# Layer 1's cross attention keys and values made inside the preceding self attention, and layer 0's feed forward with its first layers ahead of the routing

## The diff under test

A new object `Soon` holds the weights, keys, values and gates of l1x; it is loaded by `l0_ffn`, filled by `l1_attn` and read by `cross_attn16`, which for l1x is now called with `fresh=True, spread=True` and makes neither keys, values nor gates. Layer 0's feed forward is unrolled, its first layers no longer wait for the routing, and its loops' copy of the weights is gone. In `l1_attn` the 18 matmuls of `keep_busy` are replaced by key projections, the memsets move from VectorE to GpSimd, the output bias is added to x once, and the key and value projections are placed in the loops; gating is on GpSimd, the spreading DMAs are issued from SyncE.

```diff
 # l0_ffn, TensorE
-                        pe.wait_ge(sem["h_ready"], 2 * e + half + 1)
+                        if e >= 2:
+                            pe.wait_ge(sem["h_ready"], 2 * (e - 2) + half + 1)
...
+                first_layer(0)
+                for e in range(NEX):
+                    if e + 1 < NEX:
+                        first_layer(e + 1)
+                    second_layer(e)
 # l0_ffn, ScalarE
+                act.preload_act_table(ACT.Exp)
+                activate(0)
                 act.wait_ge(sem["gap_ready"], 1)
                 act.activation(t.exp[:], t.gap[:], ACT.Exp).then_inc(sem["exp_ready"], 1)
-                act.activation(relu[0:1, 0, 0:1], t.exp[0:1, 0, :], ACT.Copy).then_inc(sem["h_ready"], 2)
...
+                for e in range(1, NEX):
+                    activate(e)
 # l0_ffn, SyncE
+                for e in range(NEX):
+                    if e == SLOTS:
+                        net.soon.load(sp)
 # l1_attn, SyncE
+                for n in range(GROUPS):
+                    sp.wait_ge(sem["k_ready"], 2 * KC * (n + 1))
...
+                        sp.dma_start(net.tiles.kt[to:to + D, j // Q, 2 * n:2 * n + 2], soon.kd[j * D:(j + 1) * D, slot:slot + 2]).then_inc(soon.kt_spread[n], 16)
 # l1_attn, TensorE
-                keep_busy(pe, net, 18)
+                def project_keys(u):                  # 2 matmuls of 128x361
...
+                def project_values(b, i):             # i=0: 4 matmuls of 128x256, i=1: 2
...
+                pe.wait_ge(soon.keys_loaded, 32)
+                for u in range(4):
+                    project_keys(u)
+                for b in range(B):
+                    turn_x(b)
+                    if b % 2 == 1:
+                        project_keys(4 + b // 2)
...
-                        pe.wait_ge(sem["wt_ready"], 2 * (b - 1) + pair + 1)      # cosines
+                        pe.wait_ge(sem["cos_read"], 2 * (b - 1) + pair + 1)
...
+                for n in range(B + 3):
+                    if n < B:
+                        cosines(n, 0)
+                        project_keys(AHEAD + n)
+                    if 1 <= n <= B:
+                        weigh(n - 1)
+                    if n >= 3:
+                        project(n - 3)
+                    if n < B:
+                        cosines(n, 1)
+                    if 1 <= n <= B:
+                        project_values(n - 1, 0)
+                    if 2 <= n <= B + 1:
+                        back(n - 2)
+                    if n + 2 < B:
+                        turn_qk(n + 2)
+                    if 1 <= n <= B:
+                        project_values(n - 1, 1)
+                    if 2 <= n <= B + 1:
+                        turn_y(n - 2)
 # l1_attn, ScalarE, between the Square and the Exp of a batch's first half
+                    if pair == 0:
+                        copy_keys(AHEAD + b)
 # l1_attn, VectorE
+                def values(b, i):                     # adds bv, PSUM to soon.v1
...
-                    dve.tensor_tensor(delta[:, b % 2], summed[0:S, 1, E:2 * E], bo[:], ALU.add).then_inc(sem["out_done"], 1)
-                    dve.drain()
-                    dve.tensor_tensor(net.x[:, b, :], net.x[:, b, :], delta[:, b % 2], ALU.add)
+                    dve.tensor_tensor(net.x[:, b, :], net.x[:, b, :], summed[0:S, 1, E:2 * E], ALU.add).then_inc(sem["out_done"], 1)
 # front
-    cross_attn16(net, "l1x", biases=True, gate=True)
+        cross_attn16(net, "l1x", biases=True, fresh=True, spread=True)
```

More of the change, by code:

```diff
@@ L202, in __init__, with sb, load, rows_of @@
         self.v1 = ctx.enter_context(net.nc.sbuf_tensor(name + "_v1", [CH, B, NCH, 16 * 17 + 32 - 17], F32))
+class Soon:
+    KEYS = [(b, m) for b in range(B) for m in range(KC)]
+    V_PARTS = ((0, 2), (2, NCH))
+    SLOTS = 4
+    WIDTH = 16 * 17 + 32 - 17
+    def __init__(self, net, ctx):
+        def sb(name, shape):
+            return ctx.enter_context(net.nc.sbuf_tensor("soon_" + name, shape, F32))
+        self.net = net
+        self.wk, self.wv = sb("wk", [P, KC, E]), sb("wv", [P, KC, E])
+        self.bk, self.bv = sb("bk", [P, KC]), sb("bv", [P, E])
+        self.energy, self.gates = sb("energy", [CH, B * NCH, 8]), sb("gates", [CH, B * NCH])
+        self.kd = sb("kd", [P, self.SLOTS, KC, PADKV])
+        self.v1 = sb("v1", [CH, B, NCH, self.WIDTH])
+        self.keys_loaded, self.values_loaded, self.energy_loaded = (net.nc.alloc_semaphore(name=f"soon_{n}_loaded") for n in ("keys", "values", "energy"))
+        self.kt_spread = [net.nc.alloc_semaphore(name=f"soon_kt{n}_spread") for n in range(B // 2)]
+    def load(self, sp):
+        dram = self.net.dram
+        sp.dma_start(self.wk[:], dram["l1x_wk"]).then_inc(self.keys_loaded, 16)
+        sp.dma_start(self.bk[:], dram["l1x_bk"]).then_inc(self.keys_loaded, 16)
+        sp.dma_start(self.wv[:], dram["l1x_wv"]).then_inc(self.values_loaded, 16)
+        sp.dma_start(self.bv[:], dram["l1x_bv"].partition_broadcast(P)).then_inc(self.values_loaded, 16)
+        sp.dma_start(self.energy[:], dram["energy"]).then_inc(self.energy_loaded, 16)
+    def rows_of(self, c):
+        return CH if c < NCH - 1 else LAST
+    def heads(self, b, c):
+        return self.v1[0:self.rows_of(c), b, c, 0:16 * 17].rearrange("s (h w) -> s h w", w=17)[:, :, 0:16]
 def store(net):
@@ L554, in cross_attn16 @@
     COLS = HALF * S
-    GROUPS = ((0, 2), (2, 4), (4, B))
+    GROUPS = tuple((b, b + 2) for b in range(0, B, 2)) if spread else ((0, 2), (2, 4), (4, B))
     ctxt = None if fresh else net.context.tile
@@ L568, in cross_attn16 @@
         if biases:
[L569 to L573, removed]
+            bq = sb("bq", [P, KC])
+        if rope:
+            bk, bv = sb("bk", [P, KC]), sb("bv", [P, KC])
         if rope:
@@ L587, in cross_attn16 @@
         q2 = sb("q2", [P, 2, S])
-        v1 = net.given.v1 if fresh else sb("v1", [CH, B, NCH, H * W + V - W])
+        v1 = net.soon.v1 if spread else net.given.v1 if fresh else sb("v1", [CH, B, NCH, H * W + V - W])
         mx = sb("mx", [S, 2, P])
@@ L603, in cross_attn16 @@
         unit_free = [sem[f"unit{i}_free"] for i in range(4)]
-        kt_spread = [sem[f"kt{i}_spread"] for i in range(len(GROUPS))]
+        kt_spread = net.soon.kt_spread if spread else [sem[f"kt{i}_spread"] for i in range(len(GROUPS))]
         q_spread = [sem[f"q{i}_spread"] for i in range(2)]
-        kt_pool = [sem[f"kt{i}_pool"] for i in range(len(GROUPS))]
+        kt_pool = [sem[f"kt{i}_pool"] for i in range(3)]
         q_pool = [sem[f"q{i}_pool"] for i in range(2)]
         t_psum = (sem["t_even"], sem["t_odd"])
-        v_free = sem["v_taken" if gate else "v_ready"]
+        v_free = sem["v_ready"]
         wide = net.wide
@@ L832, in _ @@
                         project(("x", a, 0))
-                    pe.wait_ge(sem["wq_loaded"], 16)
+                    pe.wait_ge(sem["wq_loaded"], 32 if biases else 16)
                     for half in range(2):
@@ L976, in _ @@
                     pool.memset(ones[:], 1.0)
[L977 to L981, removed]
+                if not spread:
+                    if fresh:
+                        pool.memset(kt[:, :, 0:2], -1.0)
+                    else:
+                        pool.memset(kd[:, :, :, SKV:PADKV], 0.0)
+                    pool.drain().then_inc(sem["kt_clear"], 1)
                 pool.memset(mx[:], 0.0)
@@ L990, in _ @@
                     pool.drain().then_inc(sem["q4_clear"], 1)
+                if fresh and not spread:
                     for pair in range(1, B // 2):
@@ L1099, in values @@
                     for c in range(NCH):
[L1100 to L1103, removed]
+                        last = dve.tensor_copy(values_of(b, c), values_psum(b, c))
                     last.then_inc(v_free, 1)
@@ L1536, in load_expert @@
                     sp.dma_start(w2[:, slot], dram["l0f_w2"][e]).then_inc(w_loaded[slot], 16)
[L1538 to L1543, removed]
+                for e in range(NEX):
+                    if e == SLOTS:
+                        net.soon.load(sp)
+                    if e >= SLOTS:
+                        sp.wait_ge(sem["y_psum"], (e - SLOTS + 1) * B)
+                    load_expert(e, e % SLOTS)
             @block.tensor
@@ L1568, in first_layer, with second_layer @@
                         for k in range(KC):
-                            last = pe.matmul(wide[:, (2 * slot + half) % 4, 0:HALF], w1[:, slot, k, :],
+                            last = pe.matmul(wide[:, (2 * e + half) % 4, 0:HALF], w1[:, e % SLOTS, k, :],
                                              xt[:, k, half * HALF:(half + 1) * HALF], start=k == 0, stop=k == KC - 1)
                         last.then_inc(sem["h_psum"], 1)
[L1573 to L1583, removed]
+                def second_layer(e):
+                    for b in range(B):
+                        n = e * B + b
+                        if b % HALF_B == 0:
+                            pe.wait_ge(sem["h_ready"], 2 * e + b // HALF_B + 1)
```

(213 more changed lines are left out.)

153 lines of the change are left out of this document (72 added, 81 removed).

## What the kernel has to compute

```python
# layer 0, feed forward: 8 experts and a shared one, squared relu
prob = trunc(combine(softmax(top_k(xf @ Wr, 2))))
out  = sq_relu(xf @ Ws1) @ Ws2 + sum_e prob[:, e] * (sq_relu(xf @ W1[e]) @ W2[e])
# layer 1, self attention: 16 heads of 16, on unit vectors
dot    = einsum('bhqd,bhkd->bhqk', Q/|Q|, K/|K|)
scores = (1 + dot)**2 / (0.1 + (1 - dot))
out    = (scores / sum(scores)) @ V @ Wo + bo
# layer 1, cross attention: 16 heads of 16, keys and values from the context alone
K, V = ctx @ Wk + bk, ctx @ Wv + bv
gate = sigmoid((mean(|energy|) - 0.1) * 10)         # one per context token
out  = (softmax(Q @ K.T / 4) * gate) @ V @ Wo + bo
```

## Where the time went without the edit

| what | value |
|---|---|
| time, median of 3 runs | 1580.73 us (1579.8 to 1587.74) |
| the profiled execution's own time | 1593.48 us |
| its span | 1591.5 us |
| granted TensorE clock, mean of the span | 0.927 |
| TensorE matmul busy | 1421.5 us (89%) |
| TensorE weight load busy | 1084.1 us (68%) |
| VectorE busy | 780.3 us (49%) |
| ScalarE busy | 647.0 us (41%) |
| GpSimd busy | 169.0 us (11%) |

### One profiled run, no edit

How to read it: one execution, slowest core, us unless ns; L and a number is a source line. 1 busy time by engine, 2 the same in 40 slices (tenths; PEclk the granted TensorE clock), 3 DMA queues, 4 the chain that set the end, 5 groups by cost and what they waited for, 6 DMA issues and landing times. The chain is left out here.

```text
span 1591.5 us, 31740 instructions
## 1 busy us (share of the span) xinstructions
PE 1421.5 (89%) x12498; PEld 1084.1 (68%) x12498; DVE 780.3 (49%) x1760; ACT 647.0 (41%) x1680; POOL 169.0 (11%) x181
## 2 busy tenths in 40 slices
PE   7999889989878999998999986998995897799897
PEld 6776658766555768786999864667884576588632
DVE  3666667655655347630000057730004587467565
ACT  3443216633265446433444233632222676156300
POOL 3000250000010200031111400021005000300000
PEclk9999999989967989989999988899997998889999
DMA  6000240001100420064999200073502000330100
GB/s 203 2 1 1 65 71 10 3 22 40 37 1 2 95 39 4 2 221 151 342 348 343 74 3 21 1 312 120 185 21 76 1 1 2 71 43 3 64 1 21
DMA packets 43437, 120.21 MB, mean 76 GB/s; under 512 B 11679, under 2 KB 28060, under 8 KB 37776
## 3 DMA queue, kind: packets, MB, share of 16 engines
q1 hardware_dynamic: 32160, 60.61, 12.9%
q0 software_dynamic: 8256, 55.02, 10.3%
q10 hardware_dynamic: 2880, 2.62, 0.5%
HBM read 95.83 MB, written 11.00 MB: 67 GB/s over the span
## 5 line engine op out<-in xcount | busy, mean ns | idle before, releaser
L749 PE MATMUL wide<-early_kt,early_q 32*100 32x361 f32 x512 | 110.6, 524 | 6.1 <-DVE l0x_pt L1060 5.1
L2212 ACT ACTIVATE l1f_hidden<-wide,l1f_pack 128x128 f32<-128x128 f32 x160 | 58.7, 367 | 78.1 <-PE wide L2151 68.2
L113 PE MATMUL summed<-ident 128*128 128x128 f32 x360 | 51.9, 313 | 39.0 <-PEq L66 39.0
L2314 DVE TENSOR_TENSOR l1f_out<-summed,l1f_pack 128x256 f32<-128x256 f32 x20 | 8.5, 424 | 153.7 <-PE summed L2159 153.7
L113 PEld LDWEIGHTS summed<-ident 128*128 128x128 f32 x360 | 50.1, 227 | 43.4 <-issue 43.4
L2151 PEld LDWEIGHTS wide<-l1f_rt,l1f_pack 128*128 128x128 f32 x640 | 74.5, 192 | 1.8 <-issue 0.8
L2151 PE MATMUL wide<-l1f_rt,l1f_pack 128*128 128x128 f32 x640 | 74.8, 275 | 0.6 <-ACT l1f_rt L2202 0.6
L2159 PE MATMUL summed<-l1f_pack,l1f_hidden 128*128 128x256 f32 x320 | 72.4, 379 | 0.0
L1145 DVE TENSOR_REDUCE l3x_mx<-wide 100x2 f32<-100x722 f32 x64 | 57.9, 907 | 17.0 <-PE wide L749 16.9
L2747 DVE COPY l2f_out<-summed 100x512 f32<-100x512 f32 x8 | 5.5, 692 | 123.1 <-PE summed L2647 123.1
L1145 DVE TENSOR_REDUCE l1x_mx<-wide 100x2 f32<-100x722 f32 x64 | 57.9, 907 | 14.7 <-PE wide L749 14.7
(11 more groups left out here) (587 smaller groups left out, 3407.0 us busy)
## 6 DMA issues: line engine op xcount, KB each, us to landing
l2f_w<-l2f_w_dram SPq DMA_DIRECT2D x16, 1024.0 KB
ctxt<-ctxt_dram SPq DMA_DIRECT2D x4, 1083.0 KB, 18.0
l1f_sorted_x<-l1f_zeros SPq DMA_DIRECT2D x4, 640.0 KB
l1f_rows<-l1f_sorted_x SPq DMA_DIRECT2D x20, 128.0 KB
l1f_sorted_y<-l1f_out ACTq DMA_DIRECT2D x20, 128.0 KB
l0f_w<-l0f_w_dram SPq DMA_DIRECT2D x18, 128.0 KB
l1f_shared<-l1f_shared_dram SPq DMA_DIRECT2D x1, 2180.0 KB
l3f_we<-l3f_we_dram SPq DMA_DIRECT2D x1, 2048.0 KB
```

What stands on the lines that cost most here:

```text
L113: pe.matmul(net.summed[:, 1, 0:P], net.ident[:], net.ident[:], start=True, stop=True)
L749: pe.matmul(wide[0:S, i, 0:SKV], q4[R * i:R * (i + 1), g % 2, b, g // 2, :], kt[R * i:R * (i + 1), g % 2, b, g // 2, 0:SKV], start=True, s ...
L2212: act.activation(hidden[:, f, 0:P], wide[:, f % 4, 0:P], ACT.Gelu, bias=b1_of(pack[:, n % SLOTS, :], f)).then_inc(sem["h_ready"], 1)
L2314: dve.tensor_tensor(out[:, n % 2], summed[:, n % 2, 0:E], b2_of(pack[:, n % SLOTS, :]), ALU.add).then_inc(sem["y_ready"], 1)
```

## Measured

Change in run time: -1.6%.

| | before | changed |
|---|---|---|
| time, median | 1584.24 us (4 runs, 1579.8 to 1588.74) | 1560.53 us (4 runs, 1559.27 to 1561.34) |
| the profiled execution's own time | 1593.48 us | 1560.56 us |
| its span | 1591.5 us | 1558.8 us |
| layer 0's feed forward | 74.8 us | 72.0 us |
| layer 1's self attention, up to its loop | 38.1 us | 37.7 us |

The changed kernel is faster by 1.6%: the ratio of the times is 0.984, with a 95% interval of 0.9809 to 0.9872. The medians differ by 23.7 us, and the four stretches together by 24.0 us (346.2 to 322.2). The spans differ by 9 us more, in stages that the diff does not touch: the stage behind the cross attention took 256.0 us in the trace before and 242.9 after, and 241.8 to 242.5 in three variants of the kernel before. The execution before that was profiled was above its own median by 9 us, so the stretches are what is to be read.

The account below looks back on a forecast made before the run. TensorE was taken to bound all three stages. Feed forward -5, cross attention -35 and self attention +13 gave about -27 us; with 5 us kept back for waits, -22, hence 1559 us, range 1545 to 1577.

Parts of the forecast that it names:

- the 5 us that the forecast kept back for waits: Self attention's loop: 5 us held back for further waits from the shared banks, turning about -27 us into -22.
- The cross attention without keys and values: Layer 1's cross attention becomes what layer 3's already is: 126.0 against 160.6 us, 34.6 us less.
- the extra from the spreading: Layer 1's cross attention: layer 3's still spreads keys in itself, here done before, so 34.6 us is rather a lower bound.
- The self attention up to its loop: Layer 1's self attention, first part: half of the keys replace the busy matmuls and gaps, about 4 us longer.
- The loop: Self attention's loop: 33 us more matmul work, clock near full, 81 against 72.7 us, 9 us longer.
- The feed forward: Layer 0's feed forward: no wait for the routing and faster first layers, about 5 us less.
- the removed wait of 3.2 us for the routing: Layer 0's feed forward: loses the 3.2 us in which TensorE waited for the routing.
- the faster first layers: Layer 0's feed forward: its first pair of first layers should take 5.7 us like later ones, not 7.4 us.
- The way to the other side: Self attention's loop: clock stays low throughout, added work costs near 66 us, 17 free; kernel about 1594 us; slower given 0.08.

## Afterwards

### Why the prediction was right

The forecast was 1559 us within 1545 to 1577, and the kernel took 1560.53 us. The main cause is that the cross attention got 31.9 us shorter (160.6 to 128.7 us) by losing its key and value projections, while the self attention that took them over got only 10.7 us longer, because their dense matmuls kept TensorE's granted clock at 0.95 in its loop where it had been 0.67. That the number came so close is partly luck: the feed forward and the cross attention gave about 2 and 3 us less than forecast, the two parts of the self attention cost about 4 and 3 us less (its loop counted with the 5 us that the forecast kept back for waits), and these errors cancel. The steps, one by one:

- **The cross attention without keys and values.** Forecast: as long as layer 3's cross attention, which gets its keys and values from elsewhere, 126.0 against 160.6 us, 34.6 us less, and rather more because the keys are already spread. Measured: 31.9 us less (128.7 us), and 125.9 us with only the old feed forward put back, 126.2 us with the projections in a block ahead of the loop, where this stage has the same code. The old form moves too, 159.1 to 164.6 us in four traces. The price from the sibling stage held within that; the extra from the spreading did not show.
- **The self attention up to its loop.** Forecast 4 us longer; measured 0.4 us shorter (38.1 to 37.7 us). Half of the keys took the place of 18 matmuls that only kept TensorE busy, and of pauses, and this stretch now ran at 1.00 of full clock in place of 0.91. This term was mis-sized.
- **The loop.** Forecast: clock near full, 9 us longer. Measured: 0.95, and 11.1 us longer (72.7 to 83.8 us). The mechanism was right, and the forecast's reserve of 5 us for waits between the engines was not needed in full. By busy time multiplied by the granted clock, the loop held 37 us of full-clock work before (55.6 x 0.67) and 72 us after (75.4 x 0.95). This is a rough reading; by it the added 34 us, 36 us at 0.95, were paid back by 16 us of old work that now runs faster and by 9 us of idle time filled (17.1 to 8.4 us), which leaves the 11 us. So the clock is worth more than the idle time.
- **That it is the clock** rests on the variants. With the projections made in a block of 31.2 us right ahead of the loop, the loop alone fell to 0.56 and took 81.4 us, in the new order, and the kernel was at 1583.57 us, where it had been before the change. With a few matmuls that nobody reads added to every turn of the old loop, it ran at 0.94 and took 67.6 us in place of 72.7, and the old kernel became 11.7 us faster; 5.1 of these the loop shows, the rest is not located. With as much unread work as the projections bring, the old loop took 85.8 us, against 83.8 us in the new order with the projections: by that rough pair the new order is worth about 2 us. Matmuls that nobody reads in the first two turns alone did nothing (1585.27 us): the clock held for 21 us, then stayed at 0.51 for 35 us.
- **The feed forward.** Forecast 5 us less, by the removed wait of 3.2 us for the routing and 1.7 us of faster first layers. Measured 2.8 us less (74.8 to 72.0 us). Its old form took 74.8 to 77.1 us in five traces and the new one 72.0 and 72.6 us in two, so the gain is real but small; putting the old form back into the changed kernel cost 1.5 us of the median, less than the intervals. The wait went, as forecast. The step that failed is the second one, the faster first layers. TensorE's timeline of the changed kernel:

```profile
339.04 8.55 PE L1575 MATMUL wide<-l0f_xt,l0f_w 128*128 128x400 f32 x16
...
350.88 2.85 PE L1575 MATMUL wide<-l0f_xt,l0f_w 128*128 128x400 f32 x8
```

The first layers of the first two experts (the 16 matmuls of the first row) start without the wait, but take 8.55 us where they took 7.42 before and where two later ones take 5.7 (twice the second row). The clock was at half speed for much of that stretch: 0.64 on the mean of 339.0 to 347.4 us. Removing the wait did not bring the clock that the sum had counted on: with the old feed forward put back into the changed kernel, wait and all, the same matmuls took 8.56 us. What decides where the clock rises there stays open.

- **The way to the other side**, a loop at its low clock throughout with the work added, did not happen in this order. But the block ahead of the loop shows how near it was: 31.2 + 81.4 us in place of 83.8.

The Trainium skill's page "TensorE: Matmul & The Clock Gate" says in Part 1 that the default state is throttled and that activity releases it. The trace agrees in that the loop with added dense work ran at 0.95 and without it at 0.67. In the old loop, though, TensorE was busy by the profile for 33.3 of 35.9 us and stayed at 0.51; there the measurement decides.

### What to carry to other kernels

Before pricing a loop by its matmuls' durations, look at its granted clock: a loop of small matmuls at half clock can take in dense work from a neighbouring stage cheaply, here 31.2 us of it for 11.1 over the old loop and for 2.4 over the new loop without it, while the same work placed right ahead of the loop took its full 31.2 us and left the loop at 0.56. Where a sibling stage in the same trace already has the form that a change makes, its length is a good price; here it was off by 2.7 us of 34.6. To tell the clock from waits, add a few matmuls that nobody reads to every turn: if the kernel gets faster, it was the clock. If it does not, the clock is not cleared: here the same trick in the first two turns alone gained nothing, though the clock was the cause.

### What the runs showed of the hardware

TensorE was busy for 33.3 of 35.9 us at a granted clock of 0.51 and did not speed up in that time; a loop of the same work right behind 30 us of dense matmuls at 1.00 had a mean of 0.56. With 30 dense matmuls in its first two turns the loop held 0.92 for 21 us, then ran at 0.51 for 35 us. With 6 more matmuls in each turn, and 19 in the first, it had 0.94. The clock also differs between traces of the same code: the same 16 first-layer matmuls of the old feed forward took 7.42 us at 0.77 in the kernel before and 8.56 us at 0.65 in the changed kernel with the old feed forward.
